# Half-array score and value products in the two window-attention stacks, a new order of work, and a four-bank ring for transposed causal scores

**Profile.** How to read it: one execution, slowest core, us unless ns; L and a number is a source line. 1 busy time by engine, 2 the same in 40 slices (tenths; PEclk the granted TensorE clock), 3 DMA queues, 4 the chain that set the end, 5 groups by cost and what they waited for, 6 DMA issues and landing times. The chain is left out here.

```text
span 4204.3 us, 104437 instructions
## 1 busy us (share of the span) xinstructions
PE 3928.1 (93%) x42696; PEld 2751.0 (65%) x42696; DVE 3272.6 (78%) x4401; ACT 3110.0 (74%) x4045; POOL 2109.2 (50%) x1199
## 2 busy tenths in 40 slices
PE   6899999999999999957888869999999999999997
PEld 4577777777777777742333347777777777777775
DVE  4788888888888888746777558888888888888884
ACT  1688888888888888823666738888888888888884
POOL 1566666666666666510000036666666666666662
PEclk8999999999999999977999989999999999999998
DMA  2211111111111111110010022111111121111110
GB/s 76 67 40 34 60 34 50 45 34 55 40 34 60 34 35 35 33 41 31 26 35 26 20 73 60 34 50 45 34 55 39 35 60 34 50 45 34 36 34 25
DMA packets 96177, 177.75 MB, mean 42 GB/s; under 512 B 19708, under 2 KB 62200, under 8 KB 93944
## 3 DMA queue, kind: packets, MB, share of 16 engines
q1 hardware_dynamic: 93784, 172.53, 13.5%
q10 hardware_dynamic: 2080, 0.79, 0.1%
HBM read 54.38 MB, written 4.26 MB: 14 GB/s over the span
## 5 line engine op out<-in xcount | busy, mean ns | idle before, releaser
L1077 POOL TENSOR_TENSOR f_prob<-f_prob,f_sinv 128x1024 f32<-128x1024 f32 x192 | 365.4, 1903 | 850.9 <-DVE f_sinv L902 850.9
L1088 POOL TENSOR_TENSOR f_kn<-f_rot,f_ny 128x1024 f32<-128x1024 f32 x192 | 564.0, 2938 | 435.9 <-DVE f_ny L945 435.6
L747 ACT ACTIVATE f_aT<-f_ps 64x1024 f32<-64x1024 f32 x384 | 390.9, 1018 | 183.7 <-PE f_ps L569 176.9
L848 DVE TENSOR_TENSOR f_rot<-f_ps,f_tab 128x1024 f32<-128x1024 f32 x384 | 460.6, 1220 | 76.0 <-PE f_ps L510 38.6
L897 DVE TENSOR_REDUCE f_ssum<-f_prob 128x16 f32<-128x1024 f32 x192 | 234.2, 1220 | 347.8 <-ACT f_prob L791 347.8
L1593 ACT ACTIVATE ca_pt<-ca_ps 128x256 f32<-128x256 f32 (+3 forms) x928 | 328.4, 425 | 237.9 <-PE ca_ps L1618 152.4
L1081 POOL TENSOR_TENSOR f_rot<-f_rot 128x1024 f32<-128x1024 f32 x192 | 455.0, 2370 | 36.1 <-DVE f_rot L856 36.1
L856 DVE TENSOR_TENSOR f_rot<-f_ps,f_tab 128x1024 f32<-128x1024 f32 x384 | 465.3, 1212 | 0.0
L1083 POOL TENSOR_TENSOR f_rot<-f_rot 128x1024 f32<-128x1024 f32 x192 | 453.9, 2364 | 0.5 <-DVE f_rot L856 0.4
L721 ACT ACTIVATE f_qT<-f_ps 64x1024 f32<-64x1024 f32 x384 | 390.1, 1016 | 71.7 <-PE f_ps L484 69.5
L1767 DVE TENSOR_REDUCE ca_mpart<-ca_ps 128x1 f32<-128x1024 f32 (+7 forms) x384 | 338.4, 909 | 129.0 <-PE ca_ps L1634 66.3
(11 more groups left out here) (176 smaller groups left out, 8377.9 us busy)
## 6 DMA issues: line engine op xcount, KB each, us to landing
f_vB<-f_vA SPq DMA_DIRECT2D x192, 384.0 KB, 3.6
f_vB<-f_vA SPq DMA_DIRECT2D x192, 128.0 KB, 3.4
f_w_qkv<-in_Wqkv SPq DMA_DIRECT2D x12, 1536.0 KB, 8.5
f_xst<-za SPq DMA_DIRECT2D x192, 64.0 KB, 1.8
f_w_o<-in_Wo SPq DMA_DIRECT2D x12, 512.0 KB, 5.3
f_w<-in_W SPq DMA_DIRECT2D x12, 341.0 KB
f_rope<-in_rope SPq DMA_DIRECT2D x2, 1536.0 KB, 13.1
parts_scratch<-ca_part SPq DMA_DIRECT2D x6, 512.0 KB, 2.6
```

Source lines behind the costliest of these rows:

```text
L747: last = nc.scalar.activation(aT[r, :, :, :, wg, :].rearrange("p a b c d -> p (a b c) d"), ps[2][r, :].rearrange("p (a c) -> p a c", c=WIN ...
L848: nc.vector.tensor_tensor(rot1[:, x, :].rearrange("p (h d) -> p h d", d=DH), src, cos.to_broadcast([P, HEADS, DH]), ALU.mult)
L1077: nc.gpsimd.tensor_tensor(heads(prob[:, e, :]), heads(prob[:, e, :]), each_head(sinv[:, :]), ALU.mult).then_inc(a_done, 1)
L1088: nc.gpsimd.tensor_tensor(heads(kn[:, e, :]), heads(rot1[:, 1, :]), each_head(ny[:, HEADS:2 * HEADS]), ALU.mult).then_inc(k_n, 1)
```

**Starting point.**

| | before |
|---|---|
| median of three runs | 4206.59 us |
| the profiled execution: its own time, and its span | 4206.1 us, 4204.3 us |
| mean granted TensorE clock | 0.972 |
| busy in the whole span: PE, DVE, ACT, POOL | 93%, 78%, 74%, 50% |
| first stack, causal block, second stack | about 100 to 1790, 1820 to 2440, 2460 to 4190 us |

**Reference program.**

```
def local_attention(q, k, v):              # per head: bq (nw, 32, 64), bk2 and bv2 (nw, 64, 64)
    sim = einsum('bhwie,bhwje->bhwij', bq, bk2) * 8
    sim = where(mask, -max, sim)
    attn = softmax(sim, -1)
    return einsum('bhwij,bhwje->bhwie', attn, bv2)

def attn_layer(x, Wqkv, qs, ks, Wo):
    q, k, v = split(x @ Wqkv, 3)           # q, k: l2norm, scale, rotary turn
    return local_attention(q, k, v) @ Wo

def ffn_layer(x, g, b, W1, b1, W2, b2):
    a, gate = split((layernorm(x) * g + b) @ W1 + b1, 2)
    return a * gelu(gate) @ W2 + b2

for i in range(6):
    x = attn_layer(shift_tokens(x), ...) + x
    x = ffn_layer(shift_tokens(x), ...) + x

def causal(x):                             # softmax of q k^T below the diagonal, 16 heads of 8
    return softmax(where(j > i, -inf, q @ k.T * 8 ** -0.5)) @ v @ Wout + b
```

**Modification.** In the stacks the zeros go. Queries lie in 128 rows (two heads of 64), and each score product takes 64 rows and 32 columns of weights: 64 products of 64 columns for a tile instead of 32, spread over two halves of the rows and four groups of output partitions. Each value product takes 64 rows: 64 products of 32 columns for a tile instead of 32 of 64. The two row halves write different PSUM banks. ScalarE copies the queries and the weights with one instruction of 128 rows each instead of two of 64 rows. The two products that spread the roots are issued as transposes. The order of the work changes on all engines; in the cut below stand the odd tile on TensorE and ScalarE and the even one on VectorE. In the causal block plain scores come in units of at most 512 columns (40 a head instead of 24) in a ring of three banks, and transposed scores have a ring of four.

```diff
-        self.qT = sb("qT", [P, HP, 4, 2, WIN])
+        self.qT = sb("qT", [P, HP, P])
         self.kT = sb("kT", [P, 2, HP, WIN + P])
-        self.aT = sb("aT", [P, HP, 2, 2, 2, WIN])
+        self.aT = sb("aT", [P, 2, HP // 2, 2, 2, WIN])
...
-        self.nc.gpsimd.memset(self.qT[:, :, :, :, :], 0.0)
-        self.nc.gpsimd.memset(self.aT[:, :, :, :, :, :], 0.0)
...
-                        mm = nc.tensor.matmul(ps[2][:, CH + t * P:CH + t * P + P],
-                                              xr[:, t:t + 1].to_broadcast([P, P]), g.ident[:, :],
-                                              start=True, stop=True, skip_group_check=True)
+                        mm = nc.tensor.transpose(ps[2][:, CH + t * P:CH + t * P + P],
+                                                 xr[:, t:t + 1].to_broadcast([P, P]), g.ident[:, :])
...
-                    for b in range(2):
-                        for hp in range(4 * b, 4 * b + 4):
-                            for wg in range(2):
-                                for u in range(2):
-                                    w = 2 * wg + u
-                                    mm = nc.tensor.matmul(
-                                        ps[0][64 * u:64 * u + 64, hp * P + wg * 64:hp * P + wg * 64 + 64],
-                                        qT[:, hp, w, :, :].rearrange("p a b -> p (a b)"),
-                                        kT[:, 1 - e, hp, WIN * w:WIN * w + 2 * WIN],
-                                        start=False, stop=(u == 1), skip_group_check=True)
+                    for hq in range(4):
+                        for wg in range(2):
+                            for u in range(2):
+                                for hx in range(2):
+                                    hp, w = 4 * hx + hq, 2 * wg + u
+                                    for h2 in range(2):
+                                        r = slice(64 * h2, 64 * h2 + 64)
+                                        at = 64 * u + 32 * hx
+                                        col0 = h2 * CH + hq * P + wg * 64
+                                        mm = nc.tensor.matmul(
+                                            ps[0][at:at + WIN, col0:col0 + 2 * WIN],
+                                            qT[r, hp, WIN * w:WIN * w + WIN],
+                                            kT[r, 1 - e, hp, WIN * w:WIN * w + 2 * WIN],
+                                            start=False, stop=True, skip_group_check=True)
...
                 def attend():
+                    pe.wait_ge(vB_dma, 32 * (T - 1))
                     pe.wait_ge(aT_sb, T - 1)
+                    pe.nop(nofuse=True)
                     for u, through in ((1, oA_mm), (0, o_mm)):
                         v = vA if u else vB
-                        if u == 0:
-                            pe.wait_ge(vB_dma, 32 * (T - 1))
                         for hp in range(HP):
                             for h2 in range(2):
                                 h = 2 * hp + h2
-                                out = ps[2][64 * h2:64 * h2 + 64, hp * P:hp * P + P]
-                                mm = nc.tensor.matmul(
-                                    out.rearrange("p (a b i) -> p a b i", a=2, b=2)[:, :, u, :],
-                                    v[:, e, h * DH:h * DH + DH],
-                                    aT[:, hp, u, h2, :, :].rearrange("p a b -> p (a b)"),
-                                    start=True, stop=True, skip_group_check=True)
+                                for wg in range(2):
+                                    r = slice(64 * wg, 64 * wg + 64)
+                                    col0 = wg * CH + hp * 64 + u * WIN
+                                    mm = nc.tensor.matmul(
+                                        ps[2][64 * h2:64 * h2 + 64, col0:col0 + WIN],
+                                        v[r, e, h * DH:h * DH + DH], aT[r, h2, hp % 4, u, hp // 4, :],
+                                        start=True, stop=True, skip_group_check=True)
                         mm.then_inc(through, 1)
...
                 else:
+                    if S1:
+                        query_product()
+                    if S2:
+                        query_transposes()
                     if S4:
                         projection()
                     if S1:
                         key_product()
                     if S2:
                         key_transposes()
-                    if S1:
-                        value_product()
                     if S3:
                         weight_transposes()
                     if S2:
                         scores()
                     if FS:
                         token_variances()
+                    if S1:
+                        value_product()
                     if S3:
                         attend()
...
-                    for h2 in range(2):
-                        r = slice(64 * h2, 64 * h2 + 64)
-                        last = nc.scalar.activation(
-                            qT[r, :, :, h2, :].rearrange("p a b c -> p (a b) c"),
-                            ps[0][r, :].rearrange("p (a c) -> p a c", c=WIN), ACT.Copy)
-                    last.then_inc(qT_sb, 1)
+                    nc.scalar.activation(qT[:, :, :].rearrange("p a b -> p (a b)"), ps[0][:, :], ACT.Copy
+                                         ).then_inc(qT_sb, 1)
...
-                    for wg in range(2):
-                        r = slice(64 * wg, 64 * wg + 64)
-                        last = nc.scalar.activation(
-                            aT[r, :, :, :, wg, :].rearrange("p a b c d -> p (a b c) d"),
-                            ps[2][r, :].rearrange("p (a c) -> p a c", c=WIN), ACT.Copy)
-                    last.then_inc(aT_sb, 1)
+                    nc.scalar.activation(aT[:, :, :, :, :, :].rearrange("p a b c d e -> p (a b c d e)"), ps[2][:, :],
+                                         ACT.Copy).then_inc(aT_sb, 1)
...
                         key_squares()
                     if S3:
                         weights_out()
-                    if S1:
-                        norm_roots()
                     if FS:
                         deviations()
                     if S1:
+                        norm_roots()
                         values_out()
+                    if S2:
+                        exponentials()
                     if S3:
                         output_out()
-                    if S2:
-                        exponentials()
 
...
                 if e == 0:
                     if S3:
                         denominators()
-                    if S1:
-                        queries_cos()
-                        keys_cos()
-                        queries_sin()
-                    if S3:
                         inverse_denominators()
                     if FP:
                         normalise()
                     if S1:
+                        queries_cos()
+                        queries_sin()
+                        keys_cos()
                         keys_sin()
                     if S4:
                         add_attention()
                     if S1:
                         norms()
+                        guard_norms()
+                    if S2:
+                        maxima()
+                    if FP:
+                        gain()
                     if FS:
                         centre()
                     if S1:
-                        guard_norms()
+                        inverse_norms()
                     if S2:
-                        maxima()
                         subtract_maxima()
-                    if FP:
-                        gain()
                     if S1:
-                        inverse_norms()
                         scale_queries()
...
-    s_units = [(i, hf, min((i + 1) * P, (hf + 1) * 2 * CH) - hf * 2 * CH)
-               for i in range(JT) for hf in range(2) if (i + 1) * P > hf * 2 * CH]
+    s_units = [(i, quarter, min((i + 1) * P, (quarter + 1) * CH) - quarter * CH)
...
+                wait(pe, max_done, u - 2)
+                diag = quarter * CH + cols == (i + 1) * P
+                mm = nc.tensor.matmul(ps[:, u % 3, 0:cols], qs[0:HALF, b, pos[i]:pos[i] + P],
+                                      ks[0:HALF, b, quarter * CH:quarter * CH + cols],
                                       start=True, stop=not diag, skip_group_check=True)
                 if diag:
-                    mm = masked(ps[:, slot + c0 // CH, w - P:w], 0)
-                if c0 + w == cols:
...
             def ring_free(at):
 
-                if at >= 3:
-                    kind, n = t_ring[at - 3]
+                if at >= 4:
+                    kind, n = t_ring[at - 4]
...
-                todo = pieces(r)
-                for n in range(max(3, len(todo))):
+                todo = scores_in(r)
+                for n in range(max(NG, len(todo))):
                     if n < len(todo):
-                        score(*todo[n])
```

(73 more changed lines are left out.)

3 lines of the change are left out of this document (removed).

**Effect.** The kernel now needs 4.3% less time.

The kernel takes 4031.9 us (median of four runs, 4026.17 to 4036.08) where it took 4207.78 us beside it: a ratio of 0.9573, 95% interval 0.9545 to 0.9601. The forecast was 3889 us, with 3770 to 4020 us as its range. The page of the kernel after has more matmul records on TensorE (67080, where the page before has 42696) and more packets of instructions.

The account below looks back on a forecast made before the run. The prediction took TensorE to bound the stacks. From 4206.6 us it took 298 us (1.55 us for each of 192 tiles) and 20 us in the causal block, giving 3889 us, with 3770 to 4020 us as the range.

Parts of the forecast that it names:

- TensorE bounds the stacks: In the stacks: TensorE, busy 595.25 of 600 us, sets the time until VectorE's work, about 14.5 us a tile, becomes the limit.
- Twice the records take half of the time, 2 us less a tile: Stack scores and value products: 128 records take 1.1 us for scores and 1.2 us for value products, 2 us less a tile.
- The shorter spreading of roots adds next to nothing: In the stacks: the shortened products that spread the roots were said to add next to nothing; no size was given.
- New waits take back 0.45 us a tile: In the stacks: with 15.4 us left on TensorE beside 14.5 on VectorE, new waits cost an estimated 0.45 us a tile.
- The order of work counts for nothing: In the stacks: new waits were put at 0.45 us a tile whatever the order, so the order got no term.
- The causal block, 20 us less: Causal block: a fourth bank shortens TensorE's wait for exponentials, 256 more VectorE reductions give part back; about 20 us less.
- Slower if the small products do not overlap further: In the stacks: 128 more records at 33 ns add 4.2 us a tile, time near 5000 us; chance of slower 0.07.

**Why the direction was right and the size was not.**

The forecast was 318 us less, 298 of them in the stacks; it was 176 us less, and 4031.9 us lies 12 us above the range. The main cause of the gain is the scores: on half rows and 32 weight columns they take 1.41 us a tile instead of 2.02, and the shorter copy of the queries spares the key transposes 0.46 us of waiting that they would have in the new order. With the scores and that copy alone put back, the kernel took 4170.1 us, 138 us more than the changed one, and its first stack 1731.5 us, where it took 1730.0 us before the change and 1670.3 us after.

**TensorE bounds the stacks: held.** It is busy 585.92 of 600 us after, VectorE 534.13. Taking a further 0.75 us a tile off TensorE, with value products that load half of the weight columns, brought the kernel to 3955.8 us. VectorE's work was not the limit yet.

**Twice the records take half of the time, 2 us less a tile: this is the step that failed.** The forecast read the causal block rightly: products in separate parts of the array do run together. A record of the value products fell from 31 to 16 ns with four parts instead of two. But the records doubled as well, each still loads 64 weight columns, and only the moving columns were halved, from 64 to 32. So 128 records take 2.00 us where 64 took 2.01. That weight columns set this pace is shown from both sides. With 32 weight columns instead of 64 the products took 1.25 us; with 16 moving columns instead of 32 they stayed at 1.98 us. The Trainium skill, page "TensorE: Matmul & The Clock Gate", section "LDWEIGHTS (loading the stationary operand)", has the time of a weight load go by its columns and not by its rows; these two runs agree as to the columns. With the value products and their copy alone put back the kernel took 4052.8 us, so all that this part bought is 21 us, none of it in the products' own time on TensorE.

For the scores the step failed by less: 0.61 us a tile came instead of 1.0. There the change did cut the weight columns, from 64 to 32, and spread the work over eight parts. By then a record takes 11.0 ns, and with half the moving columns still 9.5 ns; the value products with 32 weight columns take 9.8 ns. Three different shapes so close together point to a price for each record of nearly 10 ns. That it is one and the same price was not isolated. The Trainium skill, page "TensorEngine Tiling (Array Packing)", section "Instruction Overhead", warns against taking a tiling factor from a dimension that is already small; the value products, whose 32 moving columns brought nothing, agree.

In the sum, 0.61 and 0.01 us stand where 2 us stood: 192 times 1.38 is 265 us that did not come.

**The shorter spreading of roots adds next to nothing: wrong.** The forecast gave no reason for it, and by luck the error brought the time nearer to the forecast. As transposes, these products are two records a pair of tiles instead of four and take 0.22 us instead of 0.67. Over 96 pairs that is 43 us of TensorE's time (estimated from the pairs shown), the second largest part of the gain beside the scores' 117 us (192 times 0.61). They were not put back alone. With the scores and their copy put back and the roots still new, the first stack was as long as before the change: there the key transposes wait 0.46 us a pair for the longer copy, which takes up what the roots give.

**New waits take back 0.45 us a tile: too much, and of another kind.** A pair of tiles took 34.90 us on average before, and the pair that recurs most after takes 33.33 us, 0.79 us a tile less. Scores and value products gave 0.62 us of it and the roots 0.22, so new waits took only about 0.05 us a tile. What did take time back was not foreseen: stops inside runs of small products, in which TensorE waits for nothing that the profile shows, 20.5 and 16.6 us in the two stacks. They go with the number of records: there were none before, about 5 us in the first stack with the value products back at 64 records a tile, and next to nothing with the scores back (four stops, 3.1 us in both stacks). Leaving out most of the weight loads left 14.0 us. The traces point to instructions that come too late: 348 packets of them come in over queue q8 after and 228 before (288 with either of the two products back), and all 250 stops in the seven traces with new products, 34 of them in the changed kernel's, end 1.2 to 1.6 us after such a packet has landed. Of the records of small products that start within 12 us of a packet, only 6 to 10% start that long after it. No run held the instructions back or brought them earlier, so this rests on the traces alone.

**The order of work counts for nothing: wrong.** With the old order under the new products the kernel took 4100.9 us, 69 us more. Its steady pair is shorter, at 33.12 us; its stops cost more, 54 us in the first stack where the new order has 20.5. Most of them stand where value products follow the scores with only four short products between; the new order has four long ones there too. So the new order earns its keep by limiting what the new products cost in stops. The three parts put back one by one lose 138, 21 and 69 us, more than the stacks' whole gain of 126 us, so they do not add up: what the order saves is a cost that the small products brought.

**The causal block, 20 us less: right in kind, half in size.** It gave 43 us. TensorE's wait for exponentials fell from 180.3 to 7.5 us in 400 us, and a wait for row maxima of 134.7 us took its place. Ring and shorter score units were not tried apart, so how they share the 43 us is open.

**Slower if the small products do not overlap further: did not happen.** They overlap; at 31 to 33 ns for each of 256 records, scores and value products would have taken about 8 us a tile, and they take 3.4 us.

**What to carry to other kernels.**

Before a product is split over parts of the array, write down for each part the weight columns it loads, the moving columns it streams and the number of records, before and after: only what sets the pace pays, and here halving the moving columns of a product that waits for its weights paid nothing. Price the small products of a pair too: one that changes its kind here gave more than a third of what the scores gave. Splitting also multiplies instructions, so compare whole pairs and not only the steady one: a better steady pair can lose to stops outside the repeats of a loop. Put the order of work back alone when a change touches both, since its worth may lie in hiding a cost that the other part brought.

**What the runs showed of the hardware that was not expected.**

- Float32 products on eight parts of 64 rows and 32 weight columns go at 11.0 ns a record with 64 moving columns (128 in 1.41 us) and at 9.5 ns with 32. On four parts with 64 weight columns they go at about 15.6 ns, whether 32 or 16 columns move, and at 9.8 ns with 32 weight columns.
- Outside the repeats of a loop body, TensorE stops inside such runs of records: after 77 of 128 it stood still for 1.69 us, with nothing in the profile to wait for. All 34 such stops of this trace end 1.2 to 1.6 us after a packet of instructions (q8) has landed, and the repeats of the loop body, for which hardly a packet comes, have none. Right after the stop of 1.69 us, the granted clock was 0.50, the lower level of 1.2 GHz, in a stretch of 2.70 us, and eight transposes took 1.97 us instead of 1.09. Such a stop costs more than its own length.
